# A second expert layer in tiles of 128 slots, two tiles ahead on TensorE, with both expert numbers in one table word

**Trace summary.** The page is one execution under the profiler, slowest core; times in us unless marked ns, Lnnn a source line. Parts: engine busy times, 40 slices in busy tenths (PEclk is TensorE's granted clock), DMA queues, the critical chain, the costliest instruction groups (busy, mean ns, idle before and its releaser), DMA issues.

```text
span 1058.3 us, 25057 instructions
## 1 busy us (share of the span) xinstructions
PE 772.7 (73%) x6976; PEld 614.8 (58%) x6976; DVE 772.6 (73%) x2764; ACT 579.6 (55%) x1067; POOL 556.7 (53%) x526
## 2 busy tenths in 40 slices
PE   2366776646899999995066776767663488999996
PEld 1355665545477777774055666656563266777774
DVE  6788888874488888885046878787776266788885
ACT  3345555410466666662189988898971044455552
POOL 0006766776177777777312253354444445667666
PEclk9778778855899999998588888798985699999998
DMA  9913433114645544440834435353101577545442
GB/s 284 301 41 126 160 136 130 51 51 152 139 101 96 97 93 94 98 91 13 236 52 111 120 128 147 91 122 122 43 33 53 174 163 176 138 110 103 107 99 46
DMA packets 158656, 122.42 MB, mean 116 GB/s; under 512 B 105344, under 2 KB 121614, under 8 KB 158536
## 3 DMA queue, kind: packets, MB, share of 16 engines
q1 hardware_dynamic: 134920, 74.87, 27.8%
q0 software_dynamic: 21024, 41.07, 14.8%
q10 hardware_dynamic: 2592, 5.01, 1.4%
HBM read 61.23 MB, written 47.04 MB: 102 GB/s over the span
## 4 chain that ended last, share of the span: by engine, by line
PE 48%; DVE 20%; issue 13%; ACT 7%; POOL 6%; DMA 4%; DVEq 1%; SPq 1%; ACTq 0%; POOLq 0%
PE ps L938 7%; PE ps L953 6%; PE ps L952 6%; PE ps L934 6%; PE ps L954 6%; PE ps L935 6%; POOL slots L521 4%; PE ps L840 3%; PE ps L980 2%; DVE xr L1198 2%; ACT xn L600 2%; DMA xs<-ys 2%; PE ps L1053 2%; DVE stage L1447 2%; DVE st L1115 2%
## 5 line engine op out<-in xcount | busy, mean ns | idle before, releaser
L691 ACT ACTIVATE eb<-ps,cw 128x256 f32<-128x256 f32 (+1 forms) x392 | 205.6, 556 | 177.1 <-PE ps L938 168.3
L1409 DVE TENSOR_TENSOR adjF<-eb,adjI 128x512 f16<-128x512 f32 x274 | 191.7, 700 | 40.8 <-ACT adjI L695 32.7
L1408 DVE CAST adjI<-eb 128x512 f16<-128x512 f32 x235 | 110.3, 469 | 59.9 <-ACT eb L691 57.0
L521 POOL DMA_INDIRECT slots<-rows,posi x64 | 65.5, 1023 | 105.5 <-DVE posi L1273 87.2
L952 PE MATMUL ps<-wx,adjI 128*128 x624 | 112.5, 219 | 0.0
L954 PE MATMUL ps<-wx,adjF 128*128 x624 | 112.4, 219 | 0.0
L953 PE MATMUL ps<-wx,adjI 128*128 x624 | 112.4, 219 | 0.0
L556 POOL DMA_INDIRECT ys<-eb,idg x80 | 83.2, 1040 | 47.2 <-issue 26.4
L1043 PE MATMUL ps<-cw,stage 128*128 128x128 f32 x256 | 47.0, 312 | 73.1 <-DVE stage L1469 73.1
L556 POOL DMA_INDIRECT out_dram<-eb,adjI x60 | 66.5, 1109 | 50.2 <-DVE eb L1420 37.5
L556 POOL DMA_INDIRECT ys<-upd,idg x76 | 79.6, 1048 | 24.1 <-issue 24.1
(11 more groups left out here) (215 smaller groups left out, 2340.4 us busy)
## 6 DMA issues: line engine op xcount, KB each, us to landing
adjI<-in_adj_dram SPq DMA_DIRECT2D x32, 1024.0 KB, 5.6
xs<-ys POOLq DMA_DIRECT2D x32, 256.0 KB, 4.4
adjI<-slots SPq DMA_DIRECT2D x59, 130.0 KB
slots<-padr ACTq DMA_DIRECT2D x18, 272.0 KB, 3.2
stage<-in_L_ffn_W_dram SPq DMA_DIRECT2D x3, 1024.0 KB, 9.5
slots<-padr SPq DMA_DIRECT2D x9, 288.0 KB, 2.5
slots<-padr POOLq DMA_DIRECT2D x6, 272.0 KB, 4.1
rows<-slots SPq DMA_TRANSPOSE x98, 3.6
```

Source lines behind the costliest of these rows:

```text
L521: nc.gpsimd.indirect_dma_start(slots[l], bass.IndirectOffsetOnAxis(ap=posi[w][:, c:c + 1], axis=0), held(l, w)[:, c * ROWS[l]:(c + 1) * RO ...
L691: last = nc.scalar.activation(place(l, hbuf(q), c), place(l, bank(q), c), ACT.Gelu, bias=bias, scale=1.0 / WS)
L1408: ch(nc.vector.tensor_copy(hi, hbuf(q)))
L1409: nc.vector.tensor_tensor(lo, hbuf(q), hi, ALU.subtract).then_inc(S["lo"], 1)
```

**Starting point.**

| | before |
|---|---|
| time, median of 3 | 1060.6 us |
| the profiled execution | 1059.97 us, span 1058.3 us |
| busy over the span: TensorE, VectorE, ScalarE, GpSimd | 73%, 73%, 55%, 53% |
| granted TensorE clock over the span | 0.853 |
| stage of the last expert layer, first to last transposing load | 840.76 to 1038.79 us |
| five pad stores at its front, from issue to landing | 5.00 us |
| scatters to the output (GpSimd, line 556) | 118, mean 1.1 us each |

**Reference program.**

```python
x = x + _L0_gnn_ref(_layernorm(x), adj, ...)      # x: (16, 512, 128) float32
x = x + _L0_ffn_ref(_layernorm(x), ...)           # top 2 of 8 experts, hidden 512
x = x + _L1_gnn_ref(_layernorm(x), adj, ...)      # graph attention
x = x + _L1_ffn_ref(_layernorm(x), ...)           # top 2 of 8 experts, hidden 256
...
def _L1_ffn_ref(x, Wg, bg, W1, b1, W2, b2):
    B, S, D, E, H, K = (4, 2048, 128, 8, 256, 2)
    gate_scores = x @ Wg + bg
    _, idx = jax.lax.top_k(gate_scores, K)
    mask = jax.nn.one_hot(idx, E, dtype=x.dtype).sum(axis=-2)
    xf = x.reshape(-1, Dv)
    mf = mask.reshape(-1, E)
    h = jax.nn.gelu(jnp.einsum('td,edh->teh', xf, W1) + b1[None], approximate=False)
    y = jnp.einsum('teh,ehd->ted', h, W2) + b2[None]
    out = jnp.einsum('ted,te->td', y, mf)
    return out.reshape(Bv, Sv, Dv)
```

**Modification.** The last expert layer takes tiles of 128 slots where it took 256, so there are 8192/128 + 28 - 1 = 91 tiles. A tile has one bank of hidden values for both experts and both chunks. TensorE does `up` of tile n + 2 and then `down` of tile n, the output banks are four in turn, and the hidden halves have four places. Both expert numbers of a tile are packed in one table word (one in units for ScalarE, one in byte offsets for TensorE), read with one load and split with a shift and a mask. An entry has four words where it had six. SyncE keeps the start of each of the last four tiles in a register and doesn't read it again for the load of ids. ScalarE performs one Gelu on a scratch cell ahead of its first tile in both layers. Every region has at least one tile in the table.

```diff
@@ -14,18 +14,21 @@
 HID = (512, 256)
 PAIRS = E * (E - 1) // 2
 NE = (E, PAIRS)
-GS = (512, 256)
-BANKS = (4, 2)
+GS = (512, 128)
+BANKS = (4, 1)
+AHEAD = 2
 NQS = (TOK * K // GS[0] + E - 1, TOK // GS[1] + PAIRS - 1)
 CAP = TOK + max(GS)
 ROWS = (288, 544)
 ROW = ROWS[0]
 NOWHERE = 1 << 20
-QN = 64
+QN = (64, 92)
+TW = 4
+SHIFT = 12
 WBYTES = 2 * P
 PAD1, PAD2, BLOCK = 5, 11, 6
 assert (PAIRS + 1 - PAD2) % BLOCK == 0
-assert all(nq % 4 == 3 and nq <= QN for nq in NQS)
+assert all(nq % 4 == 3 and nq <= qn for nq, qn in zip(NQS, QN))
 EPS = 1e-5
 SLOPE = 0.2
 NEG = -float(2 ** 53)
...
@@ -308,29 +311,46 @@
 
             if l == 0:
                 return wx[f][:, bass.ds(e * (2 * HID[0]) + k * HID[0] + c * P, n)]
-            return wy[f][c][k][:, :].bitcast(U8)[:, bass.ds(e, 2 * P)].bitcast(F16)
-
-        def chosen(eng, l, n, regs):
-
-            own = regs[0:(1 + l)]
-            eng.load(own, tab[l][0:1, bass.ds(n * 6 + 1, 1 + l)])
-            return [eng.snap(r, min_val=0, max_val=E - 1 - l) + s for s, r in enumerate(own)]
+            e, s = e
+            return wy[f][c][k][:, s * P:(s + E - 1) * P].bitcast(U8)[:, bass.ds(e, 2 * P)].bitcast(F16)
+
+        def pick(eng, l, n, regs):
+
+            col = n * TW + 1 + (l == 1 and eng is nc.tensor)
+            eng.load(regs[0], tab[l][0:1, col:col + 1])
+            if l == 1:
+                eng.reg_alu(regs[1], regs[0], SHIFT, ALU.logical_shift_right)
+                eng.reg_alu(regs[0], regs[0], (1 << SHIFT) - 1, ALU.bitwise_and)
 
         def chunks(l, m, es):
 
             if l == 0:
                 return [(m, es[0], m)]
-            return [(2 * m + o, es[m], o) for o in range(2)]
+            return [(2 * s + o, es[s], o) for s in range(2) for o in range(2)]
 
         def place(l, buffer, c):
 
-            return buffer[:, 0:N] if l == 0 else buffer[:, c % 2 * GS[1]:(c % 2 + 1) * GS[1]]
+            return buffer[:, 0:N] if l == 0 else buffer[:, c * P:(c + 1) * P]
+
+        def split(l, n, m):
+
+            if l == 0:
+                return hhi[n % 2][:, m * N:(m + 1) * N], hlo[n % 2][:, m * N:(m + 1) * N]
+            return hhi[0][:, n % 4 * N:(n % 4 + 1) * N], hlo[0][:, n % 4 * N:(n % 4 + 1) * N]
+
+        def ybank(l, n):
+
+            return bank(4 + n % (2, 4)[l])
+
+        def yfree(l):
+
+            return (1, 3)[l]
 
         def pad_dma(eng, l, e):
 
             at = NE[l] * CAP
             if e < NE[l]:
-                at = eng.value_load(tab[l][0:1, 6 * e + 3:6 * e + 4], min_val=0, max_val=NE[l] * CAP)
+                at = eng.value_load(tab[l][0:1, TW * e + 3:TW * e + 4], min_val=0, max_val=NE[l] * CAP)
             return eng.dma_start(slots[l][bass.ds(at, GS[l]), :].rearrange("(p h) r -> p (h r)", p=P),
                                  padr[l][:, :].bitcast(U32))
...
@@ -418,6 +438,8 @@
             with sp.Fori(2, NP) as i:
                 load_adj(A, i)
 
+            places = [sp.alloc_register(f"place{k}") for k in range(4)]
+
             def pads(l, *regions):
 
                 sp.wait_ge(R[l]["tab"], 1)
@@ -429,7 +451,8 @@
 
                 S = M[l]
                 wait_alone(sp, (S["up"], BANKS[l] * (n - 3)))
-                at = sp.value_load(tab[l][0:1, bass.ds(n * 6, 1)], min_val=0, max_val=NE[l] * CAP)
+                sp.load(places[k], tab[l][0:1, TW * n:TW * n + 1])
+                at = sp.snap(places[k], min_val=0, max_val=NE[l] * CAP)
                 sp.dma_start_transpose(xg[k][:, 0:2 * GS[l]].rearrange("p (c s) -> p c s", c=2),
                                        slots[l].bitcast(F16)[bass.ds(at, GS[l]), 0:2 * D]).then_inc(S[f"ld{k}"], 16)
 
@@ -680,24 +703,35 @@
 
                 regs = [act.alloc_register(f"expert{l}_{s}") for s in range(1 + l)]
 
+                def first_bias(e, own):
+
+                    if l == 0:
+                        return bx[0][:, bass.ds(e * NC[0] + own, 1)]
+                    e, s = e
+                    return bx[1][:, own * E + s:(own + 1) * E + s - 1].bitcast(U8)[:, bass.ds(e, 4)].bitcast(F32)
+
                 def hidden(n, k4):
-                    es = chosen(act, l, n, regs)
+                    pick(act, l, n, regs)
+                    es = [act.snap(r, min_val=0, max_val=(E - 1, 4 * (E - 2))[l]) for r in regs]
+                    if l == 1:
+                        es = [(e, s) for s, e in enumerate(es)]
                     for m in range(BANKS[l]):
                         at = BANKS[l] * n + m
                         q = (BANKS[l] * k4 + m) % 4
                         wait_alone(act, (S["lo"], at - 3), (S["up"], at + 1))
                         for c, e, own in chunks(l, m, es):
-                            bias = bx[l][:, bass.ds(e * NC[l] + own, 1)]
+                            bias = first_bias(e, own)
                             last = nc.scalar.activation(place(l, hbuf(q), c), place(l, bank(q), c), ACT.Gelu, bias=bias, scale=1.0 / WS)
                         last.then_inc(S["gelu"], 1)
                         if l == 0 and m == 0:
                             wait_alone(act, (S["y"], n - 1))
-                            nc.scalar.activation(hhi[k4 % 2][:, 0:N], bank(q), ACT.Gelu, bias=bias, scale=1.0 / WS).then_inc(S["hi"], 1)
+                            nc.scalar.activation(split(0, n, 0)[0], bank(q), ACT.Gelu, bias=bias, scale=1.0 / WS).then_inc(S["hi"], 1)
 
                 act.wait_ge(R[l]["tab"], 1)
                 act.wait_ge(s_q, 2)
                 if l == 1:
                     act.wait_ge(s_m, 2)
+                nc.scalar.activation(zt[:, 12 + l:13 + l], off[:, 0:1], ACT.Gelu)
                 hidden(0, 0)
 
                 def body(n, k4):
...
@@ -939,19 +974,22 @@
                     last.then_inc(S["up"], 1)
 
                 def down(n, k4, m, es):
-                    k = k4 % 2
                     if m == 0:
-                        wait(pe, S["yr"], n - 1)
+                        wait(pe, S["yr"], n - yfree(l))
+                    if l == 1:
+                        for i, e in enumerate(es):
+                            second_bias(n, e, i == 0)
                     pe.wait_ge(S["lo"], BANKS[l] * n + m + 1)
                     if l == 0 and m == 0:
                         pe.wait_ge(S["hi"], n + 1)
+                    hi, lo = split(l, n, m)
                     for c, e, own in chunks(l, m, es):
                         for h in range(g // P):
-                            at = c * g + h * P
-                            o = bank(4 + k)[:, h * D:(h + 1) * D]
-                            nc.tensor.matmul(o, hhi[k][:, at:at + P], weight(l, e, own, 1, 0), start=(m == 0 and own == 0 and h == 0), stop=False)
-                            nc.tensor.matmul(o, hhi[k][:, at:at + P], weight(l, e, own, 1, 1), start=False, stop=False)
-                            last = nc.tensor.matmul(o, hlo[k][:, at:at + P], weight(l, e, own, 1, 0), start=False,
+                            at = h * P if l == 0 else c * P
+                            o = ybank(l, n)[:, h * D:(h + 1) * D]
+                            nc.tensor.matmul(o, hi[:, at:at + P], weight(l, e, own, 1, 0), start=(l == 0 and m == 0 and h == 0), stop=False)
+                            nc.tensor.matmul(o, hi[:, at:at + P], weight(l, e, own, 1, 1), start=False, stop=False)
+                            last = nc.tensor.matmul(o, lo[:, at:at + P], weight(l, e, own, 1, 0), start=False,
                                                     stop=(c == 3 and h == g // P - 1))
                     if m == BANKS[l] - 1:
                         last.then_inc(S["y"], 1)
@@ -965,46 +1003,64 @@
                 regs = [[pe.alloc_register(f"expert{l}_{k}{s}") for s in range(1 + l)] for k in range(4)]
                 known = {}
 
-                def look_up(n, s):
-                    at = n * 6 + (1, 4)[l] + s
-                    pe.load(regs[n % 4][s], tab[l][0:1, at:at + 1])
+                def look_up(n):
+                    pick(pe, l, n, regs[n % 4])
 
                 def experts_of(n):
                     if n not in known:
-                        known[n] = [pe.snap(r, min_val=0, max_val=(E - 1) * (1, WBYTES)[l]) for r in regs[n % 4]]
+                        known[n] = [pe.snap(r, min_val=0, max_val=(E - 1, (E - 2) * WBYTES)[l]) for r in regs[n % 4]]
+                        if l == 1:
+                            known[n] = [(e, s) for s, e in enumerate(known[n])]
                     return known[n]
 
-                def second_bias(k4, e):
-                    b2 = b2w[0][:, bass.ds(e * D, D)] if l == 0 else b2w[1][:, :].bitcast(U8)[:, bass.ds(e, 2 * D)].bitcast(F16)
-                    b2 = b2.rearrange("p (o d) -> p o d", o=1).to_broadcast([P, g // P, D])
-                    return nc.tensor.matmul(v3(bank(4 + k4 % 2)[:, 0:g], D), low[:, P:2 * P], b2, start=False, stop=False)
+                def second_bias(n, e, start):
+                    if l == 0:
+                        b2 = b2w[0][:, bass.ds(e * D, D)]
+                    else:
```

(90 more changed lines are left out.)

**Outcome.** The kernel now needs 6.4% more time.

The kernel after the change takes 1132.9 us (median of 4, 1131.47 to 1135.05) against 1063.13 us for the kernel before beside it: a ratio of 1.0641, with a 95% interval of 1.0606 to 1.0676. It is 70 us slower. The prediction had 1115 us with a range of 1085 to 1140 us.

What follows compares the result with a forecast made beforehand. The prediction took SyncE's issue queue to bound the second expert stage: 90 intervals of 2.86 us are 257 us, plus 4 us, so 63 us more; 1060 + 63 - 6 = 1117 us. It predicted 1115 us, range 1085 to 1140 us.

Steps and rivals of the forecast that it cites:

- The direction and its reason: Second expert stage: 91 tiles for 59 at 2.86 us each take 261 us, 63 more; slower by over 1%: 0.83.
- The wrong engine: Second expert stage: TensorE only looks busy; SyncE has no slack, with a rhythm of 3.20 us per tile before the change.
- SyncE's price per tile: SyncE in the second expert stage after the change: 0.38 + 0.78 + 1.20 + 0.50 = 2.86 us per tile.
- The gap ahead of the load of ids: SyncE's gap before each tile load: 0.83 us before, entered as 0.50 us once one table read is gone.
- the gap ahead of the transposing load: SyncE's gap between tile load and transposing load: register work, not waiting, kept at 0.78 us.
- The allowance for what rounds lose: Second expert stage: the steady rhythm lost some 3 per cent to transfers; 4 us added to 257 us.
- TensorE's price per tile: TensorE in the second expert stage: 26 matmuls per tile, at most 26 x 87 ns = 2.26 us, below SyncE's 2.86 us.
- The issue of a transposing load: SyncE, second expert stage: the issue hardly depends on tile size, so 1.20 us is kept for 128 slots.
- the rival by which it would shrink with the tile: Issue shrinks, register gaps overlap, TensorE paces at 1.9 us per tile; kernel about 1030 us; faster by over 1%: 0.12.
- The ends: Before and after the second expert stage: smaller pads and one scatter fewer behind the last tile give back about 6 us.
- The clock: Upper side: TensorE idles between tiles and may get less than full clock; tiles about 3.1 us, kernel near 1138 us.

**Why the prediction was right, and where it missed.**

**The direction and its reason held.** The step was that the stage costs a price per tile in the queues that issue work, which halving a tile doesn't halve, so 91 tiles cost far more than 59. Measured: the stage grew from 198.0 to 266.5 us, by 68.5 of the 74 us between the two profiled executions, while the mean price of a tile fell only from 3.41 to 2.96 us. The main cause of the slowdown is this fixed price, and after the change it is TensorE's. The queue of TensorE performs 23 register, table and wait instructions per tile before and after, though the matmuls went from 38 to 26. The matmuls of a tile of 128 slots take 1.46 us (measured with fixed weights), and the tile takes 3.04 us in the steady part of the stage. The other 1.6 us are the read of the table and the register instructions for the addresses of weights. With the table read alone left out on TensorE, the kernel took 1097.9 us for 1132.9; with fixed weights and no read, 1092.0 us. What tiles of 128 slots alone would cost, without the other parts of the change, was not measured.

**The wrong engine was named, already for the kernel before.** The prediction said that TensorE only looked busy and that SyncE, the engine without slack, set the pace. SyncE had hardly any slack: its queue waited for 5.9 of 180 us. But TensorE had none: it waited for no tile in these 180 us. When SyncE was spared its second read in the kernel before, up to 0.7 us per tile, TensorE did 1368 matmuls in 120 us where it had done 1367, and SyncE waited for 51 us. When TensorE was spared its table reads instead, it waited for tiles for 18 of 180 us and went from 3.34 to 3.30 us per tile. These kernels took 4.8 us less (ratio 0.9955, 0.9937 to 0.9972) and 2.8 us less (0.9967, 0.9940 to 0.9995). So both queues were nearly equally full, and the one in front, by some 0.04 us per tile, was TensorE's.

**SyncE's price per tile was mis-sized.** The prediction put it at 2.86 us: 3.20 us less the read of 0.27 us and a few register steps. It measured 2.33 to 2.34 us. The gap ahead of the load of ids fell from 0.83 to 0.25 us and not to 0.50, and the gap ahead of the transposing load, taken to stay at 0.78 us, fell to 0.53. The register step behind a read took 0.16 us in the old kernel and takes 0.05 us where the value goes into a kept register. With the second read put back, SyncE's round rose to 2.87 us and the kernel took 1137.0 us for 1132.9, within the noise of the two. So SyncE didn't set the pace of 3.04 us. The allowance for what rounds lose was small too: some 3 per cent were named and 4 us entered, 1.6 per cent of 257 us, while the old stage of 198.0 us was 12.4 us longer than 58 rounds of 3.20 us.

**TensorE's price per tile was the step that failed.** The prediction took the mean of the old stage, 87 ns per matmul, as an upper bound: 26 x 87 ns = 2.26 us. It is no bound; 3.04 us were measured, 117 ns per matmul. In the old stage 14 of 38 matmuls per tile had 256 columns and lay 0.11 us apart, and register instructions ran while they did; in the multiplication by the second weights six matmuls shared two weight addresses, and now three do. With 128 columns a matmul takes 0.056 us when nothing else is in the queue. A product of three with its two new addresses takes 0.22 to 0.23 us for 0.17, and the table read and its unpacking leave TensorE idle for 0.48 us per tile on average.

**That the total came close is luck.** The 2.86 us that were wrongly put on SyncE happen to lie 0.2 us below the 3.04 us of TensorE, which were taken for at most 2.26. With SyncE's measured 2.34 us as the price of a tile the same sum gives 90 x 0.52 = 47 us less, an estimate from these rows.

**The issue of a transposing load was right.** 1.20 us was taken and 1.19 us measured, so the rival by which it would shrink with the tile is out. The Trainium skill's page Perfetto Trace Analysis (DMA Instruction, HWDGE) says that the profiled time of such an instruction does not hold the movement of the data, and its section on what "DMA-bound" means counts an issuing queue that is solid with such instructions as a limit of its own. This case agrees in part: with fixed weights on TensorE, adding a read to SyncE's queue cost 36 us (1092.0 to 1127.9), with the same bytes moved, but the two issues fill only 0.34 + 1.19 of its 2.88 us, and register work fills the rest.

**The ends went the other way.** 6 us were to come back from smaller pads and a shorter tail. The pads did land sooner (medians of the three queues that store them 2.4 to 4.1 us before, 1.8 to 2.8 us after), but the first load came 1.6 us later and the tail was 4.4 us longer. The first load came between 839.1 and 842.3 us in the kernels that share this front, so the 1.6 us are within the noise. Part of the tail is only a shift: at the end of the stage TensorE turns to a tile 6.7 us after the issue of its load (measured to the register instruction ahead of the tile's first matmul), where it had been 4.1 us, because SyncE now runs ahead of it. Counted from TensorE's first such start to its last, the stage grew from 199.4 to 270.8 us, by 71.4.

**The clock stayed.** That TensorE might idle between tiles and be granted a lower clock was how, by the prediction, the kernel could end near 1138 us. The windows of the stage show 1.00 from 860 us to 1120 us, although TensorE had gaps of up to 0.6 us in every tile. In kernels where it waited for tiles the granted clock fell at times: with fixed weights, where it waited up to 2.8 us, to 0.90 to 0.97 in windows of 50 us, and with the table read alone left out to 0.97 in one of three.

**What to carry to other kernels.**

Before making tiles smaller, add up per engine queue what a tile costs that doesn't depend on its size: table reads, unpacking, address registers, waits, the issue of transfers. A mean time per matmul from a stage with large operands hides these costs, because part of them runs under the matmuls; it must not be used as a bound for small ones. A queue in a steady rhythm without pauses need not be the one that sets the pace: look whether the next engine ever waits for it, and count the pace at the engine that does the work. When two queues are within a few per cent of each other, relieving one says little about the pace after a change that loads both, and only undoing each side in turn tells which one sets it.

**What the runs showed of the hardware.**

- Matmuls of 128 columns, each with a weight load of its own, ran 56 ns apart with fixed addresses (26 in 1.46 us). Where three matmuls shared two new addresses in registers, they took 0.22 to 0.23 us for 0.17; where six shared two, as in `down` of the kernel before, most still lay 0.055 us apart (951.16 to 951.33 us, three steps).
- A read of one table word holds a queue for 0.27 to 0.30 us. On TensorE, with its shift and mask, it left the engine idle for 0.45 to 0.60 us per tile with matmuls of 128 columns, and leaving it out gained 35 us over 91 tiles. In the kernel before, leaving out two such reads per tile gained 2.8 us over 59 tiles, because another queue was right behind.
- The issue of a transposing load took 1.19, 1.21 and 1.25 us for 128, 256 and 512 rows of 512 bytes.
